# Load orders of x and y, the order of the last group, and filler matmuls in a fused attention and expert kernel

**Profile.** One profiled execution on the slowest core, in us unless ns is written; L12 is line 12 of the kernel. 1 busy time (PEld: TensorE's weight loads), 2 busy tenths in 40 slices (PEclk: granted clock), 3 DMA queues, 4 the chain that ended last, 5 costly groups with the idle time before them and its releaser, 6 DMA issues.

```text
span 1143.8 us, 21448 instructions
## 1 busy us (share of the span) xinstructions
PE 1126.4 (98%) x8619; PEld 948.0 (83%) x8619; DVE 926.5 (81%) x1741; ACT 357.8 (31%) x662; POOL 54.1 (5%) x24
## 2 busy tenths in 40 slices
PE   6999999999999999999999999999999999999998
PEld 5888888888888888888888888788888888888887
DVE  5989878879879789798798799888767777867775
ACT  4334333333332342433433334323222211122210
POOL 0000000000000000000000000110000022221112
PEclk9999999999999999999999999999999999999999
DMA  8414205115125024034033177875549923333312
GB/s 253 150 56 150 83 28 167 66 41 160 60 65 161 34 92 158 11 111 139 21 111 130 45 274 266 332 226 171 183 131 337 353 86 104 97 116 115 98 37 93
DMA packets 99812, 151.81 MB, mean 133 GB/s; under 512 B 7426, under 2 KB 84354, under 8 KB 97026
## 3 DMA queue, kind: packets, MB, share of 16 engines
q1 hardware_dynamic: 98706, 135.76, 36.6%
q10 hardware_dynamic: 1008, 14.68, 3.1%
HBM read 95.88 MB, written 54.54 MB: 132 GB/s over the span
## 4 chain that ended last, share of the span: by engine, by line
PE 95%; DMA 2%; DVE 1%; SPq 1%; issue 0%; ACT 0%; DVEq 0%; ACTq 0%
PE psum L921 46%; PE psum L996 25%; PE psum L1014 5%; PE psum L904 3%; PE psum L873 2%; PE psum L889 2%; PE psum L1048 2%; PE psum L1030 2%; DMA f_raw<-y_scratch 2%; PE psum L262 2%; PE psum L933 2%; PE psum L882 1%; PE psum L1032 1%; PE psum L945 1%; PE psum L898 1%; DMA m_x<-in_x 0%
## 5 line engine op out<-in xcount | busy, mean ns | idle before, releaser
L921 PE MATMUL psum<-z,w_hi 128*128 128x512 f32 x1536 | 481.6, 395 | 0.0
L921 PEld LDWEIGHTS psum<-z,w_hi 128*128 128x128 f32 x1536 | 282.5, 188 | 55.7 <-issue 0.4
L921 PE MATMUL psum<-z,w_lo 128*128 128x512 f32 x768 | 300.3, 391 | 0.0
L996 PE MATMUL psum<-f_wform,f_act_hi 128*128 128x512 f32 (+1 forms) x912 | 280.9, 390 | 2.1 <-DVE f_act_lo L1436 2.1
L996 PEld LDWEIGHTS psum<-f_wform,f_act_hi 128*128 128x128 f32 x912 | 168.9, 189 | 35.7 <-DVE f_act_lo L1436 2.5
L996 PE MATMUL psum<-f_wform,f_act_lo 128*128 128x512 f32 (+1 forms) x456 | 176.6, 387 | 0.0
L921 PEld LDWEIGHTS psum<-z,w_lo 128*128 128x128 f32 x768 | 144.0, 188 | 31.8
L996 PEld LDWEIGHTS psum<-f_wform,f_act_lo 128*128 128x128 f32 x456 | 86.0, 189 | 17.8
L848 POOL TENSOR_TENSOR f_xn<-f_x,_bbase 128x1024 f32<-128x1024 f32 x16 | 50.6, 3161 | 1011.8 <-DVE f_x L1486 681.3
L1183 ACT ACTIVATE f_act_hi<-f_act_sum 128x512 fp32r<-128x512 f32 x64 | 40.4, 632 | 119.4 <-DVE f_act_sum L1430 45.3
L1183 ACT ACTIVATE f_act_hi<-f_raw 128x512 fp32r<-128x512 f32 x56 | 33.6, 626 | 105.5 <-DVE f_raw L1518 65.1
(11 more groups left out here) (170 smaller groups left out, 1481.4 us busy)
## 6 DMA issues: line engine op xcount, KB each, us to landing
w_forms<-f_prep_lo SPq DMA_DIRECT2D x16, 896.0 KB, 5.3
f_wform<-w_forms SPq DMA_DIRECT2D x7, 2048.0 KB, 13.3
f_wform<-w_forms ACTq DMA_DIRECT2D x7, 2048.0 KB, 17.0
w_st<-in_wqkvT SPq DMA_DIRECT2D x7, 1536.0 KB, 6.4
w_forms<-f_prep_hi SPq DMA_DIRECT2D x16, 640.0 KB, 6.4
m_x<-in_x SPq DMA_DIRECT2D x16, 512.0 KB, 4.0
y_scratch<-a_ysb SPq DMA_DIRECT2D x32, 256.0 KB, 2.9
f_raw<-y_scratch SPq DMA_DIRECT2D x8, 1024.0 KB, 6.1
```

Of the source, the lines that this page charges most:

```text
L921: mm = pe.matmul(dst, w[:, c, x, :], zs, start=(c == 0 and i == 0), stop=(c == KC - 1 and i == 2))
L996: mm = pe.matmul((prod_bank[i], bank[0])[part][:, cols], a[:, c, :], wform[i][:, w, c, cols], start=(i < 4 and c == 0 and n == 0), stop=(c ...
```

**Old kernel.**

- device time, median of 3: 1147.35 us (1146.01 to 1151.09)
- the profiled execution: device time, span: 1145.63 us, 1143.8 us
- PE busy in the span: 1126.4 us (98%)
- DVE, ACT, POOL busy: 926.5 us (81%), 357.8 us (31%), 54.1 us (5%)
- chain that ended last: PE 95%, DMA 2%, DVE 1%, SPq 1%
- PE busy in 0:5, 5:10, 20:25, 25:30 us: 1.62, 2.37, 3.00, 2.87 us
- PE busy in 60:80 us: 18.60 us
- one `mix` of a pair, when nothing delays it: 1.78 us
- load of the second group's y (1024 KB) in the chain of waits: from 715.03 to 735.27 us
- weight form, 2048 KB each; loads of forms 4, 5, 6 requested ahead of that y: median 13.3 us to landing

**Task.**

```python
x = x + attn(cond(x, cond_128, W0, b0, W1, b1, W2, b2, weight, bias_k), w_attn, w_proj, adapter_wte, gating)
x = x + ffn(cond2(x, cond_128, conv_weight, c_weight, fside), W_base, b_base, W_router, A, B)

# cond: a router network, and a mix of 8 expert weights for each of 32 samples
h = gelu(emb @ W0 + b0); h = gelu(h @ W1 + b1)
att = softmax(h @ W2 + b2)                       # 32 x 8
agg_w = einsum('bk,koi->boi', att, weight); agg_b = att @ bias_k
z = einsum('boi,bih->boh', agg_w, x) + agg_b     # 32 x 64 x 1024
# attn: 32 heads of 32, rotary, causal over 64 rows, 10 adapter rows, then y @ w_proj.T
# cond2: grouped convolution of 9 taps + c @ c_weight.T + bias
# ffn: x @ W_base.T + b_base, top-2 routing over 8 experts, low rank 16
```

**Change tried.** Four places change. In the prologue SP requests the fifth, sixth and seventh pair of x (numbers 4, 5, 6) among the bias and Q weight loads instead of behind them and behind ten constants. In the same place PE executes 13 matmuls of a 128 x 128 tile of ones between the steps of the router network, DVE copies its half of the aggregated weights ahead of K's low part and hands its second half to ACT, waits for the constants later, and does the low part of pair 14 later. At the passage from attention to the output projection, SP requests the y of the second group ahead of weight form 6, and ACT and DVE take A11 and A22 of the second group ahead of the last y copy and of `out11`/`out12` of the first. In the last group PE takes product 4 (bank bA, the first row's left half) last and in two halves, where it took product 6 (bank bB, the second row) last and in two halves; adds and stores follow that order.

```diff
@@ Sync.begin
             for u in range(1, NU):
+                if u == 1:
+                    Sync.load_x(sp, NX)
                 sp.dma_start(aggb[u][:], aggb_dram[:, u * UT:(u + 1) * UT].broadcast_to([P, UT])).then_inc(aggb_in[u], 16)
+            Sync.load_x(sp, NX + 1)
             Sync.load_w(sp, Q_)
+            Sync.load_x(sp, NX + 2)
@@ class Tensor
+        def keep_busy(pe, count):
+            for _ in range(count):
+                pe.matmul(bank[4][:, 0:P], busy[:], busy[:], start=True, stop=True)
         def begin(pe):
+            pe.wait_ge(busy_set, 1)
+            Tensor.keep_busy(pe, 5)
             pe.wait_ge(mlp_in, 16)
...
+            Tensor.keep_busy(pe, 1)      # behind the second layer
...
+            Tensor.keep_busy(pe, 5)      # ahead of wait_ge(soft, 5)
...
+            Tensor.keep_busy(pe, 1)      # ahead of wait_ge(attT_copied, 1)
...
+            Tensor.keep_busy(pe, 1)      # ahead of wait_ge(att_spread, 1)
@@ Scalar.begin
-            for i0, i1 in HALVES:
-                for b in range(2):
-                    agg_copy(lambda o, i: act.activation(o, i, ACT.Copy), 0, b, i0, i1).then_inc(agg_copied[0], 1)
-                if i0 == 0:
-                    act.wait_ge(aggb_wide, 1)
-                    act.activation(aggb[0][:], turned_bank[:], ACT.Copy).then_inc(aggb_in[0], 16)
+            Scalar.agg(act, 0, *HALVES[0])
+            act.wait_ge(aggb_wide, 1)
+            act.activation(aggb[0][:], turned_bank[:], ACT.Copy).then_inc(aggb_in[0], 16)
+            Scalar.agg(act, 0, *HALVES[1])
+            act.wait_ge(agg_copied[1], 2)
+            Scalar.agg(act, 1, *HALVES[1])
@@ Vector.begin
-            Vector.weight_lo(dve, K_)
             dve.wait_ge(agg_mm, 2)
             dve.wait_ge(cleared, 1)
-            for i0, i1 in HALVES:
-                for b in range(2):
-                    agg_copy(dve.tensor_copy, 1, b, i0, i1).then_inc(agg_copied[1], 1)
+            for b in range(2):
+                agg_copy(dve.tensor_copy, 1, b, *HALVES[0]).then_inc(agg_copied[1], 1)
+            Vector.weight_lo(dve, K_)
@@ sync, behind mix_sync.begin: load_x(4) goes, and the last loop starts at UP + 3 instead of 5
@@ sync, last attention step
-                    for i in range(4, NPROD):
-                        load_form(i)
+                    load_form(4)
+                    load_form(5)
+                    load_y(1)
+                    load_form(6)
@@ tensor, product, last group: the halved bank is bA, and the order is 5, low rank, 6, 4
-                parts = 2 if G == 2 * NJ - 1 and prod_bank[i] is bB else 1
+                halved = G == 2 * NJ - 1 and prod_bank[i] is bA
+                if halved and i == 0:
+                    pe.wait_ge(conv_set, 2 * NP)
+                parts = 2 if halved else 1
...
                 product(G, 6)
+                if G == 2 * NJ - 1:
+                    product(G, 4)
@@ scalar, behind the last attention step
             attend_copies(m)
+            high(1, A11)
+            high(1, A22)
             y_copy(m)
-            next_forms(1)
+            next_forms(1, 2)
@@ vector, first step and first group
                 if n == 0:
-                    mix_on(NP - 1, NP)
+                    mix_vector.add(dve, NP - 1)
...
+                if n == 0:
+                    mix_vector.low(dve, NP - 2)      # behind avbd
...
                     share12(0)
-                    out11(0)
-                    out12(0)
-                    for f in (A11, A22):
-                        low(1, f)
+                    low(1, A11)
+                    low(1, A22)
                     add_up(1, S1)
                     add_up(1, S2)
+                    out11(0)
                     low(1, S1)
                     low(1, A12)
+                    out12(0)
@@ vector, last group
                     share12(G)
                     split_hidden(G)
-                    out11(G)
                     out12(G)
                     share21(G)
+                    row2(G)
                     for part in range(2):
                         cols = slice(HALF // 2 * part, HALF // 2 * (part + 1))
                         dve.wait_ge(prod, NPROD * G + 7 + part)
-                        dve.wait_ge(u21_set, G + 1)
-                        dve.tensor_tensor(x1[:, 1, :].rearrange("p (s n) -> p s n", s=2)[:, :, cols],
-                                          (bB, bank[0])[part][:, cols].rearrange("p (s n) -> p s n", s=1)
-                                          .broadcast_to([P, 2, HALF // 2]), u2[:, :, cols], ALU.add).then_inc(row2_set, 1)
+                        dve.tensor_tensor(x1[:, 0, cols], (bA, bank[0])[part][:, cols], x_of(G, 0)[:, cols], ALU.add
+                                          ).then_inc(row1_set, 1)
```

More of the change, by code:

```diff
@@ L108, in mixing @@
     wst, whi, wlo, whi_f, w_first, w_hi, w_lo = first_weights
-    tiny_at, small_at, aggT_at, x_at, aggb_at = places
+    tiny_at, small_at, aggT_at, x_at, aggb_at, busy_at = places
     bank = [psum[:, 512 * i:512 * (i + 1)] for i in range(8)]
@@ L137, in mixing @@
     aggb_diag = sb("aggb_diag", [UB, UB, NC])
+    busy = Space(nc, "m", busy_at).take("busy", [P, P])
     aggT = Space(nc, "m", aggT_at).take("aggT", [P, NP, 2, NC])
@@ L146, in mixing @@
     ones_set = sem("m_ones_set")
+    busy_set = sem("m_busy_set")
     ctx_mm = sem("m_ctx_mm")
@@ L281, in begin, with agg @@
             act.wait_ge(cleared, 1)
-            for i0, i1 in HALVES:
-                for b in range(2):
-                    agg_copy(lambda o, i: act.activation(o, i, ACT.Copy), 0, b, i0, i1).then_inc(agg_copied[0], 1)
-                if i0 == 0:
-                    act.wait_ge(aggb_wide, 1)
-                    act.activation(aggb[0][:], turned_bank[:], ACT.Copy).then_inc(aggb_in[0], 16)
+            Scalar.agg(act, 0, *HALVES[0])
[4 more added lines that the diff above has]
+            Scalar.agg(act, 1, *HALVES[1])
+        def agg(act, q, i0, i1):
+            for b in range(2):
+                agg_copy(lambda o, i: act.activation(o, i, ACT.Copy), q, b, i0, i1).then_inc(agg_copied[q], 1)
         def weight_hi(act, x):
@@ L299, in begin @@
         def begin(dve):
+            dve.memset(busy[:], 1.0).then_inc(busy_set, 1)
             dve.memset(ones[:], 1.0).then_inc(ones_set, 1)
@@ L579, in program @@
             (place(kbd_pad), place(qr), place(bbase), [place(t) for t in (x8[0], prob[0], pT[0], vbd)],
-             [place(t) for t in (vT, aprob, aT, ysb)]))
+             [place(t) for t in (vT, aprob, aT, ysb)], attn.at))
         mix_sync, mix_clear, mix_tensor, mix_scalar, mix_vector = parts
@@ L642, in _ @@
             mix_sync.begin(sp)
-            mix_sync.load_x(sp, 4)
             for dst, src in ((wte[:, 0:KC * NA], "wteT"), (cosT[:], "cos"), (sinT[:], "sin"), (mask[:], "mask"), (ident[:], "ident"),
@@ L647, in _ @@
             mix_sync.load_w(sp, V_)
-            for i in range(5, NP):
+            for i in range(UP + 3, NP):
                 mix_sync.load_x(sp, i)
@@ L780, in proj_group @@
                     put_aside(G - 1, 1)
-                load_y(G + 1)
+                if G >= 1:
+                    load_y(G + 1)
                 load_x(G + 1, 1)
@@ L810, in ffn_group @@
                     spread(2 * (G - NJ + 2) + 1)
-                store_out(G, 0)
+                if G < 2 * NJ - 1:
+                    store_out(G, 0)
             for G in range(NJ - 1):
@@ L817, in _, with store_columns @@
                 ffn_group(G)
[L818 to L822, removed]
+            def store_columns(done, cols):
+                sp.wait_ge(row1_set, 2 * (2 * NJ - 1) + done)
+                sp.dma_start(out[NB - 4:NB - 2, :, cols].rearrange("b c l -> (b c) l"), x1[:, 0, cols]
+                             ).then_inc(stored[0], 16)
+            store_columns(1, slice(HALF, L))
+            store_out(2 * NJ - 1, 1)
+            store_columns(2, slice(0, HALF // 2))
+            store_columns(3, slice(HALF // 2, HALF))
             sp.wait_ge(y_out, 16 * NG * NU)
-            sp.wait_ge(stored[0], 16 * NJ)
-            sp.wait_ge(stored[1], 16 * (NJ + 1))
+            sp.wait_ge(stored[0], 16 * (NJ + 2))
+            sp.wait_ge(stored[1], 16 * NJ)
         @block.gpsimd
@@ L998, in product @@
                                            skip_group_check=True)
-                    if part == parts - 1 or i == NPROD - 1:
+                    if part == parts - 1 or i == 4:
                         mm.then_inc(prod, 1)
@@ L1043, in low_rank @@
             def low_rank(G, dst, t, part):
-                dsts = (dst[:, 0:HALF // 2], bank[0][:, HALF // 2:HALF]) if G == 2 * NJ - 1 and dst is bB else (dst[:],)
+                dsts = (dst[:, 0:HALF // 2], bank[0][:, HALF // 2:HALF]) if G == 2 * NJ - 1 and dst is bA else (dst[:],)
                 for n, to in enumerate(dsts):
@@ L1099, in group @@
                     convolve(2 * (G - NJ + 1))
-                product(G, 4)
+                if G < 2 * NJ - 1:
```

(18 more changed lines are left out.)

**Outcome.** The edit hardly moved the run time (-0.4%).

| | before | after |
|---|---|---|
| device time, median of 11 each | 1149.66 us (1145.69 to 1151.20) | 1144.36 us (1141.72 to 1145.96) |
| ratio, 95% interval | | 0.996 (0.9948 to 0.9972) |
| the profiled execution: time, span | 1145.63, 1143.8 us | 1144.36, 1142.5 us |
| mean granted clock of all executions (reported to 0.001 each) | 0.9969 (71 executions) | 0.9997 (11) |

The change makes the kernel 0.4% faster, 4.6 us by the ratio. The two profiled executions differ by only 1.3 us, because the one of before is among its fastest. So the traces explain one part, and the spread of before the other. In 46 of them the mean granted clock was 0.997 or less, and these took 1149.8 us in the mean; the other 25 took 1146.6 us. The trace of before has a granted clock of 0.998, that of after 1.000.

A forecast was written before the change was run, and what follows sets the result against it. PE, busy 98% of the span, sets the time, so only its pauses, the slow clock after one, and the end can shrink: 3.2 + 1.2 + 2.8 + 0.4 = 7.6 us, giving 1139.7 us (8 in 10: 1136.0 to 1143.8).

The forecast's parts named there:

- 1.3 us near 740 us: Start of the second projection group: low granted clock of 0.72 after PE's 2.1 us pause costs some 1.3 us more.
- The prologue, 3.2 us forecast: Prologue, x pairs 4 and 5: x requested earlier lets the second mix start near 23.4 us, projections follow; gains 3.2 us.
- slow case: Form 6 lowers the clock again (3.5 us), held bias and Q loads stop the prologue 5 us: 1149 us; slower: 0.02.
- The 1.2 us before the first scores: Before the first attention scores: the 1.4 us wait shortens as DVE's queue loses one low part of 1.22 us.
- The passage, 2.8 us forecast: Second projection group's start: y ahead of form 6 removes most of the 2.1 us pause and the low clock; net 2.8.
- 0.6 us were forecast: Passage to the output projection: form 6, now landing last near 735.3, leaves a PE pause of some 0.6 us.
- The fillers, "worth little": Prologue matmuls of ones: little gain, as granted clock was 1.00 already; two single ones may delay the aggregation 0.2 us.
- The end, 0.4 us forecast: Kernel's end: the last add of 0.69 us and the last store both halve, gaining 0.4 us.

**Why the prediction was wrong.**

The forecast was a gain of 7.6 us, to 1139.7 us (8 times in 10 between 1136.0 and 1143.8), with more than 0.5% gained as the likely case. Measured were 0.4% (ratio 0.996, interval 0.9948 to 0.9972) and 1144.36 us.

**The main cause of the measured gain** is that the clock falls less often behind PE's pauses, at two places: the mixes for x pairs 4 and 5, and the passage to the output projection. The mean granted clock rose from 0.9969 in 71 executions of the kernel before to 0.9997 in 11 of the changed one, which is 0.28% or about 3.2 us of 4.5 us between the means of the same executions (1148.7 and 1144.2 us). The rest, 1.3 us, remains at full clock (an estimate by subtraction: 1145.2 against 1143.9 us); no run splits it, and the shorter end is some 1 us in the traces.

Of ten traces of the kernels and their variants, the clock fell in the prologue in three of five with the old order of x and in one of five with the new; at the passage in three of five with the old order and POOL's additions, and in none of the five without that pause. Each fall cost 1.7 to 1.8 us by the windows' clocks. These two places don't account for all: 26 of the 71 executions lost more than two falls cost, and none of those was traced.

That pauses cost more than their length was in the forecast for one place only (1.3 us near 740 us). The other, behind the pause ahead of x pair 5, didn't show in the one trace at hand, but in others of the same prologue code: the granted clock was 0.71 in the window from 25 us with the passage alone changed, and 0.66 in the window from 30 us with the fillers alone added. With the changed prologue it fell to 0.71 there once. Requesting x in the new order alone took the estimated loss from 3.5 to 1.8 us and gave 0.9984 (0.9972 to 0.9996); the prologue as a whole gave 0.9973 (0.9958 to 0.9987), with 1.7 us lost. The whole change left 0.3 us, and 1.1 us in its variant without POOL's additions.

**The prologue, 3.2 us forecast: this is the step that failed.** It said that with x requested earlier the mix of pair 5 would start near 23.4 us instead of 27.18 and the projections at 25.73 us instead of 28.96. They started at 26.00 and 27.77 us, and two pauses of 0.80 and 2.14 us for pairs 6 and 7 followed: PE reached pair 5 only 1.2 us earlier where 3.8 us were forecast, and lost that again. Two causes show in the traces. First, five fillers take 2.50 us in a gap that was shorter, and three single ones 0.8 us each, which puts the aggregation at 10.57 instead of 9.16 us. Second, the request of pair 4 waits until the first buffer is free; moved ahead of the bias and Q weight loads it holds these up for 5.0 us while the transfers do little (190 and 130 GB/s in 10:20 us instead of 237 and 301). The forecast had named this stop of 5 us, but only in its slow case, and put it at nothing in the sum. (The two terms of that slow case, 3.5 and 5 us, give 1148.2 us and not 1149.) How the loss divides between fillers and queue wasn't measured: the two variants that could have told had a slow start.

At a later matmul, a small adapter product in the second attention step, the two traces stand at 147.46 us after and 146.01 us before, a loss of 1.45 us where 4.4 us of gain were forecast (3.2 and the 1.2 below). With before's prologue in three other kernels it came at 147.36, 147.62 and 149.11 us, and with the changed prologue in three others at 146.82, 146.97 and (without the fillers) 147.84 us. So the trace of before, from which the forecast was made, was a lucky one.

**The 1.2 us before the first scores: nearly right.** The wait fell from 1.4 to 0.26 us. Behind it, 0.35 us of a new wait stands for `a_vT`, which ACT reached only behind the high part of pair 15 (1.06 us from 67.48 us), an operation that the pause before had covered. Net, 0.8 us are left of the 1.2.

**The passage, 2.8 us forecast: right in its gross size, wrong in its cause and its rest.** The forecast read the pause of 2.1 us as y landing last. y's high part was ready at 735.99 us, early enough: in its usual 0.69 us the low part would have ended at 736.7 us, and PE had work until 737.3. It took until 739.40 us because POOL was adding from 735.88 to 738.85 us. With POOL's two additions replaced by a memset, and y still requested last, the low part took 0.69 us and PE was busy 5.00 of 5 us in both windows from 735 to 745 us. The new order does avoid the pause: counted by matmuls, PE is 1.45 us behind before ahead of it and 2.47 us ahead of before at 742 us, so 3.9 us are gained, 2.1 of pause and 1.8 of low clock. That was forecast as 3.4 us, and weight form 6 delays nothing, where 0.6 us were forecast. But the additions only moved to 740.5 and 747.0 us and block DVE there, so by the next stage the lead was down to 0.8 us (817.27 against 816.50 us at its first matmul). Net that is 2.2 us from the passage, against 2.8 forecast. With the additions gone from the changed kernel too, PE had no pause from 735 to 755 us. The passage changed alone gave 0.9989 (0.9974 to 1.0004), which the noise doesn't part from nothing.

The Trainium skill, page "SBUF — State Buffer", section "SBUF: two separate sides", states that VectorE and GpSimd share one pair of ports as an exclusive lock, taken also by a VectorE operation with two SBUF inputs against a GpSimd operation that reads SBUF, and that the loser blocks for the whole instruction. This case agrees: low parts, which have two SBUF inputs, took 3.37 and 2.54 us instead of 0.69 us beside POOL's additions.

**The fillers, "worth little": right.** Alone they gave 0.9999 (0.9988 to 1.0010), and the changed kernel without them took 1143.45 us against 1144.36 us. Their cost was larger than forecast (1.4 against 0.2 us at the aggregation), and they may have had a use: with them the bias matmul took 1.12 us in four of four traces, without them between 1.12 and 2.07 us in six; no run puts a time on it. The forecast took the granted clock of 1.00 at the start as full speed, which it isn't in every execution.

**The end, 0.4 us forecast: too small.** From the start of the last add to the end of the span it went from 3.65 to 2.7 us. The new order of the last group cost part of it in a wait of 0.22 us for `f_u`.

**The base.** The forecast started from the median of three, 1147.35 us; the kernel before has 1149.66 us over 11 executions. With that base the same 7.6 us would have led to 1142.1 us, so about half of the distance between 1139.7 and 1144.36 us is the base, and the other half the gain.

**What to carry to other kernels.**

Look at several executions before a pause is priced: a pause of 2 to 3.5 us of PE cost its length in one execution and 1.7 to 1.8 us more at the lower clock in the next, and a single trace shows one draw. A request that must wait for a free buffer holds up all that stands behind it in the queue's list, so try it behind the loads that can start at once (no run here did). When an operation of DVE takes several times its usual duration, look at POOL in the same microseconds before blaming what it was waiting for.

**What the hardware showed that wasn't expected.**

- A pause of PE of about the same length was followed by a low clock in some executions and not in others: behind 2.13 us near 739 us the clock was 0.72 in the window, behind 2.15 and 2.16 us of the same code in two other kernels it was 1.00. In the prologue 3.28 us passed without a fall, and 2.23 us didn't. What decides it wasn't tested.
- At the start PE ran at about half speed under a granted clock of 1.00: 64 records of mixes took 10.23 and 10.26 us in two traces and 7.41 us in others. In another trace the bias matmul at 12.78 us took 1.41 us, between the 1.12 and 2.07 us of the others, so the speed changed within it; in the two slow traces it changed near 20 us (an estimate: at half speed from 14.88 to 20.5 us, the 64 records take the 10.23 us measured). The Trainium skill, page "TensorE: Matmul & The Clock Gate", section "What's actually happening", says that the number of slow matmuls at a kernel's start varies from run to run; the traces agree.
